# Moving the last steps of five engines behind a jump, and reordering VectorE's tests

**Profile.** One profiled execution on the slowest core, in us unless ns is written; L12 is line 12 of the kernel. 1 busy time (PEld: TensorE's weight loads), 2 busy tenths in 40 slices (PEclk: granted clock), 3 DMA queues, 4 the chain that ended last, 5 costly groups with the idle time before them and its releaser, 6 DMA issues.

```text
span 55.2 us, 1105 instructions; the slowest of 8 cores (53.4 to 55.2 us)
## 1 busy us (share of the span) xinstructions
PE 47.0 (85%) x391; PEld 36.6 (66%) x392; DVE 38.3 (69%) x103; ACT 32.4 (59%) x66; POOL 13.2 (24%) x33
## 2 busy tenths in 40 slices
PE   2999995989999987997919999999999686679920
PEld 2999974866756856883709999888887253237610
DVE  0700889596089199469841988999999999149970
ACT  0900827032399668025924799999999999600520
POOL 4300008998000000400049999200000000000000
DMA  0479999989999999999999999999999999992264
GB/s 0 82 220 288 277 269 322 344 145 89 85 85 90 88 88 74 83 86 93 88 85 83 93 77 74 98 72 87 86 89 80 88 85 81 85 76 15 60 228 107
DMA packets 3752, 6.41 MB, mean 116 GB/s; under 512 B 673, under 2 KB 2209, under 8 KB 3618
## 3 DMA queue, kind: packets, MB, share of 16 engines
q0 software_dynamic: 2592, 3.15, 72.2%
q1 hardware_dynamic: 1008, 3.12, 19.2%
q10 hardware_dynamic: 146, 0.07, 0.6%
HBM read 15.24 MB, written 0.52 MB: 285 GB/s over the span
## 4 chain that ended last, share of the span: by engine, by line
PE 34%; DMA 32%; DVE 18%; POOL 6%; issue 3%; ACT 3%; DVEq 0%
DMA f_w_linear<-wl 32%; PE f_bank L266 11%; PE f_bank L323 7%; PE f_bank L271 4%; PE f_bank L308 4%; PE f_bank L315 3%; POOL f_w_linear L247 3%; PE f_bank L286 3%; DVE f_x L558 2%; DVE f_x_less L555 2%; DVE f_bn L563 2%; DVE f_seen L503 2%; DVE f_xq L572 2%; POOL f_rms L258 2%; DVE f_e L632 2%
## 5 line engine op out<-in xcount | busy, mean ns | idle before, releaser
L351 PE MATMUL f_bank<-f_x_T,f_w_gating 128*128 128x256 fp8e4 (+1 forms) x160 | 14.4, 251 | 0.0
L351 PEld LDWEIGHTS f_bank<-f_x_T,f_w_gating 128*128 128x128 fp8e4 x160 | 13.0, 98 | 1.3
L381 PE MATMUL f_bank<-f_w_linear,f_acts 128*128 128x384 fp8e4 (+1 forms) x64 | 8.2, 274 | 1.9 <-DMA f_w_linear<-wl 1.8
L381 PEld LDWEIGHTS f_bank<-f_w_linear,f_acts 128*128 128x128 fp8e4 x64 | 4.6, 98 | 5.5 <-DMA f_w_linear<-wl 4.0
L323 PE MATMUL f_bank<-s_W,f_h_T 128*128 128x256 f32 x32 | 7.7, 390 | 0.0
L266 PE MATMUL f_bank<-f_idle 128*128 128x128 bf16 x66 | 6.3, 285 | 1.0 <-DVE f_idle L512 1.0
L266 PEld LDWEIGHTS f_bank<-f_idle 128*128 128x128 bf16 x66 | 6.0, 135 | 1.0 <-DVE f_idle L512 1.0
L323 PEld LDWEIGHTS f_bank<-s_W,f_h_T 128*128 128x128 f32 x32 | 5.6, 190 | 1.5 <-DVE f_h_T L548 0.5
L247 POOL DMA_DIRECT2D f_w_gating<-wg x8 | 4.6, 607 | 6.5 <-DMA s_x_t<-x 6.5
L503 DVE SCALAR_TENSOR_TENSOR f_seen<-f_w_gating,f_seen 128x512 uint32<-128x512 uint32 x8 | 5.5, 684 | 0.0
L247 POOL DMA_DIRECT2D f_w_linear<-wl x10 | 5.4, 545 | 0.0
(11 more groups left out here) (93 smaller groups left out, 58.9 us busy)
## 6 DMA issues: line engine op xcount, KB each, us to landing
f_w_gating<-wg POOLq DMA_DIRECT2D x8, 256.0 KB, 17.6
s_x_t<-x SPq DMA_DIRECT2D x2, 512.0 KB, 5.9
s_W<-W SPq DMA_DIRECT2D x1, 1024.0 KB, 11.2
f_w_linear<-wl POOLq DMA_DIRECT2D x3, 192.0 KB, 15.6
s_first<-first SPq DMA_DIRECT2D x1, 546.0 KB, 8.5
out<-f_e SPq DMA_DIRECT2D x2, 192.0 KB, 2.0
f_w_linear<-wl POOLq DMA_DIRECT2D x2, 96.0 KB, 17.4
f_w_linear<-wl POOLq DMA_DIRECT2D x3, 64.0 KB, 17.9
```

Of the source, the lines that this page charges most:

```text
L351: mm = pe.matmul(dst[j % 2][:, i * OWN + r0:i * OWN + r1], w[:, g, k, i * P:(i + 1) * P], x_T[:, k, r0:r1], start=(k == 0), stop=(k == KD ...
L381: mm = pe.matmul(y_ps[c * OT + t], acts8[:, k, t * P:(t + 1) * P], w8_linear[c][:, k, :], start=(k == 0), stop=(k == HB - 1))
```

**Old kernel.**

| what | value |
|---|---|
| median of 3 runs | 56.29 us (56.11 to 57.02) |
| the profiled execution, its own time | 56.61 us |
| its span on the slowest core (core 4) | 55.2 us |
| spans of the eight cores | 53.4 to 55.2 us |
| PE busy | 47.0 us (85%) |
| VectorE (DVE) busy | 38.3 us (69%) |
| ScalarE (ACT) busy | 32.4 us (59%) |
| GpSimd (POOL) busy | 13.2 us (24%) |
| core 4, share of DMA f_w_linear<-wl in the chain that ended last | 32% |

**Computes.**

```python
x = x + xattn(ctx_512, layernorm(x), W0, a_self0, a_neigh0, b0, W1, a_self1, a_neigh1, b1)
x = x + ffn(layernorm(x), w_gating, w_linear)

def ffn(x, w_gating, w_linear):
    gate_value = gelu(dot8(x, w_gating[0]))        # dot8: fp8 inputs
    activations = gate_value * dot8(x, w_gating[1])
    return dot8(activations, w_linear)             # 2048 x 512
```

**Modification.** All engines now end their fast program with an unconditional jump to a block `ends`, which is placed behind the general program. The hints belong to this jump. In `ends` stand the last two additions, the step that makes `bad`, TensorE's products that sum the flag, the last two stores, the flag itself, the wait for it, and the conditional branch; `done` follows directly. GpSimd waits for the last sums ahead of its jump. On VectorE the halving of `seen` moves ahead of l3, the tests of the squares ahead of l4, and `bad` behind the last two additions. The no-ops in `done` go.

```diff
@@ -195,6 +195,7 @@
         squared = sem("squared")
         y_ready = sem("y_ready")
         out_ready = sem("out_ready")
+        big_ready = sem("big_ready")
         bad_ready = sem("bad_ready")
         bad_summed = sem("bad_summed")
 
@@ -205,6 +206,12 @@
                 return w8_gating[:, i, :], wg_loaded[i]
             k, n, c = WL_PARTS[i]
             return w8_linear[c][:, k:k + n, :].rearrange("p k d -> p (k d)"), wl_loaded[i]
+        def store(engine, i):
+            t, c0, c1 = Y_PARTS[i]
+            engine.wait_ge(out_ready, i + 1)
+            engine.dma_start(T["out"][t * P:(t + 1) * P, c0:c1], out_t[:, t, c0:c1]).then_inc(stored, 16)
 
         def sync_program(sp):
             def load_x(i):
@@ -216,9 +223,11 @@
             sp.dma_start(W1[:, :, :], T["W1"]).then_inc(W1_loaded, 16)
             announce(sp)
             sp.wait_ge(wl_loaded[STORE_PIECE], 16)
-            for i, (t, c0, c1) in enumerate(Y_PARTS[:-1]):
-                sp.wait_ge(out_ready, i + 1)
-                sp.dma_start(T["out"][t * P:(t + 1) * P, c0:c1], out_t[:, t, c0:c1]).then_inc(stored, 16)
+            for i in range(OT):
+                store(sp, i)
+        def sync_end(sp):
+            store(sp, OT)
 
         def gpsimd_program(pool):
             G = nc.gpsimd
@@ -258,6 +267,7 @@
             G.tensor_tensor(rms[:, :], mean_squares[:, :], half[:, 0:NT], ALU.pow).then_inc(rms_ready, 1)
             for piece in pieces[EARLY_LOADS:]:
                 load_weights(piece)
+            pool.wait_ge(y_ready, len(Y_PARTS))
 
         def tensor_program(pe):
             def keep_warm(n, free_bank):
@@ -383,6 +393,7 @@
                     if first + n == HB:
                         mm.then_inc(y_ready, 1)
 
+        def tensor_end(pe):
             pe.wait_ge(bad_ready, 1)
             pe.matmul(ok_ps[0:1, 0:1], bad[:, 0:1], ones[:, 0:1], start=True, stop=False)
             for i in range(LATE):
@@ -475,9 +486,15 @@
                 act.wait_ge(loaded, 16)
                 act.wait_ge(squared, PAIRS // 2 + i)
                 A.activation(square[:, 0, 0:values.shape[1]], values, ACT.Square, accum_out=late_sumsq[:, i:i + 1]).then_inc(squared, 1)
-            t, c0, c1 = Y_PARTS[-1]
-            act.wait_ge(out_ready, len(Y_PARTS))
-            act.dma_start(T["out"][t * P:(t + 1) * P, c0:c1], out_t[:, t, c0:c1]).then_inc(stored, 16)
+        def scalar_end(act):
+            store(act, OT + 1)
+        def add_rows(dve, i):
+            t, c0, c1 = Y_PARTS[i]
+            dve.wait_ge(y_ready, i + 1)
+            nc.vector.tensor_tensor(out_t[:, t, c0:c1], y_ps[i], x1[:, t, c0:c1], ALU.add).then_inc(out_ready, 1)
 
         def vector_program(dve):
             V = nc.vector
@@ -625,31 +642,31 @@
                 V.tensor_copy(acts8[:, s * PAIR:(s + 1) * PAIR, :].rearrange("p k n -> p (k n)"), act16[:, s % 2, :],
                               saturate=True).then_inc(acts_ready, 1)
 
-            def add_rows(i):
-
-                t, c0, c1 = Y_PARTS[i]
-                dve.wait_ge(y_ready, i + 1)
-                V.tensor_tensor(out_t[:, t, c0:c1], y_ps[i], x1[:, t, c0:c1], ALU.add).then_inc(out_ready, 1)
-
             see(f"g{PAIRS - 1}")
-            for i in range(5):
+            for i in range(3):
                 see(f"l{i}")
             halve_seen(256)
+            see("l3")
             dve.wait_ge(squared, PAIRS // 2)
             step(V.tensor_scalar(ok[:, NT:], sumsq[:, :], SQUARES_MAX, None, ALU.is_lt))
             step(V.tensor_reduce(ok_min[:, :], ok[:, :], AX.X, ALU.min))
             mark(V.tensor_scalar(known_bad[:, :], ok_min[:, :], -BAD, BAD, ALU.mult, ALU.add))
-            add_rows(0)
-            add_rows(1)
+            see("l4")
+            add_rows(dve, 0)
+            add_rows(dve, 1)
             for piece in ("l5", "l6"):
                 dve.wait_ge(weights(piece)[1], 16)
             see_words(w8_linear[1][:, 0:8, :].rearrange("p k d -> p (k d)"))
             see("l7")
-            step(V.tensor_reduce(big[:, :], seen[:, 0:256], AX.X, ALU.max))
+            V.tensor_reduce(big[:, :], seen[:, 0:256], AX.X, ALU.max).then_inc(big_ready, 1)
+        def vector_end(dve):
+            V = nc.vector
+            add_rows(dve, 2)
+            add_rows(dve, 3)
+            dve.wait_ge(big_ready, 1)
             V.scalar_tensor_tensor(out=bad[:, :], in0=big[:, :], scalar=BIG_SCALE, in1=known_bad[:, :],
                                    op0=ALU.mult, op1=ALU.add).then_inc(bad_ready, 1)
-            add_rows(2)
-            add_rows(3)
             dve.wait_ge(bad_summed, 1)
             V.tensor_scalar(bad_flag[0:1, 0:1], ok_ps[0:1, 0:1], SQUARES_MAX, 0.5, ALU.is_lt, ALU.is_lt).then_inc(flag_ready, 1)
 
@@ -658,6 +675,14 @@
         tensor_program(nc.tensor)
         scalar_program(nc.scalar)
         vector_program(nc.vector)
+    def ends():
+        sync_end(nc.sync)
+        tensor_end(nc.tensor)
+        scalar_end(nc.scalar)
+        vector_end(nc.vector)
+    return ends
 
 
 def dense_program(nc, T, S, sem, stored):
@@ -1003,22 +1028,24 @@
 
             hints.append((engine, engine.mark_branch_hint_location()))
 
-        fast_program(nc, T, S, sem, bad_flag, flag_ready, stored, announce)
-        for engine in engines:
-            engine.wait_ge(flag_ready, 1)
-        redo = nc.values_load(bad_flag[0:1, 0:1], min_val=0, max_val=1,
-                              skip_runtime_bounds_check_because="VectorE writes the result of a comparison, 0 or 1")
+        ends = fast_program(nc, T, S, sem, bad_flag, flag_ready, stored, announce)
         for engine, far in hints:
-            engine.br_cond(redo > 0, "redo", "done").branch_hint(far)
+            engine.br("ends").branch_hint(far)
         with nc.body("redo"):
             for engine in engines:
                 engine.wait_ge(stored, 16 * FAST_STORES)
             nc.all_engine_barrier()
             dense_program(nc, T, S, sem, stored)
             nc.br("joined")
+        with nc.body("ends"):
+            ends()
+            for engine in engines:
+                engine.wait_ge(flag_ready, 1)
+            redo = nc.values_load(bad_flag[0:1, 0:1], min_val=0, max_val=1,
+                                  skip_runtime_bounds_check_because="VectorE writes the result of a comparison, 0 or 1")
+            for engine in engines:
+                engine.br_cond(redo > 0, "redo", "done")
         with nc.body("done"):
-            for engine in (nc.scalar, nc.vector, nc.tensor, nc.gpsimd):
-                engine.nop()
             nc.sync.wait_ge(stored, 16 * FAST_STORES)
             nc.br("joined")
         nc.switch_bb("joined")
```

**Estimate beforehand.** The prediction took the last store's issue and landing on the slowest core to set the end. 56.29 us less 0.53 for earlier additions plus 0.1 for the jumps gave about 55.85 us, range 55.3 to 56.6.

**Effect.** The edit cost 2.6% of the run time.

The changed kernel took 57.59 us (57.45 to 57.72, 4 runs) against 56.20 us (55.94 to 57.02, 4 runs), a ratio of 1.0264 with an interval of 1.0212 to 1.0315. The forecast was 55.85 us. In the profiled executions seven of its eight cores span 55.0 to 56.1 us, one 53.5 us; before, they spanned 53.4 to 55.2 us. The granted clock is not behind it: on core 6, the slowest, it is 1.00 until 52.5 us, by when the last sums are made, and 0.84 only behind them.

A forecast was written before the change was run, and what follows sets the result against it.

The forecast's parts named there:

- the landing of the last store: End of the slowest core: ScalarE's store issued at about 52.97 us lands at 54.67, taking about 1.7 us as before.
- The earlier additions: VectorE on the slowest core: last additions start at 52.45 us instead of 52.99, a gain of 0.53 us.
- The flag's path: bad at about 52.95 us, flag still at 53.6, SyncE at its last wait at 54.3, ahead of the store's landing.
- The price of the jumps: The engines' jumps into the end block, VectorE's in a 0.3 us wait: 0.1 us subtracted from the gain.
- The rival that the prediction named: Code of `ends` late at ScalarE's jump before its store: 1.5 us instead of break-even 0.6 gives 57.2 us; slower had 0.08.

The follow-up runs named there:

- the jump alone: Changed kernel with VectorE's old order: bad ahead of the last two additions, halving and square tests behind l4; 59.72 us, ratio 1.0361 to the kernel before.
- the reorder alone: Kernel before with only VectorE's new order, all engines still branching behind the flag; 57.22 us, ratio 0.9948 to the kernel before.
- all jumps early: Changed kernel with every engine's jump moved forward, e.g. SyncE and GpSimd behind their last load, TensorE ahead of l2; 63.88 us, ratio 1.1076.
- TensorE's jump alone early: Changed kernel with only TensorE's jump moved ahead of weight piece l2; 63.87 us against 57.70 for the kernel before.
- TensorE's jump behind its sum: Changed kernel with only TensorE's jump moved behind its sum for the flag; 57.95 us, ratio 1.0247 to the kernel before.
- the jump behind the stores: Changed kernel with the jump behind additions, stores, bad, TensorE's sum and flag; GpSimd waits for the flag before jumping; 57.77 us, ratio 1.0267.

**Why the prediction was wrong.**

**The main cause.** The jump ahead of the last steps moved the fetching of code into the last stores. Four packets of code (three of 8 KB, one of 16 KB) follow a jump by 1 to 2.5 us. Before, the only far branch came behind the flag, and they started when the last store had landed (55.22 us against 55.19 on the slowest core). After the change they ran from 53.3 to 54.9 us, behind a store issued at 52.35. Of this store's 144 packets 36 came late, that is more than 1.35 us behind its issue, where before all had started by 1.30 us; it landed in 3.7 us instead of 1.7. With the jump alone the kernel was slower by 3.6% (1.8 to 5.5%), with the reorder alone faster by 0.5% (0.1 to 0.9%). The late packets follow the number of packets of code near the stores: none gave none (the kernel before, and seven cores with the reorder alone, on one of which ten packets came 0.1 us late); one gave nine (the eighth core, and with all jumps early, where it was eight on one core); three gave 12 to 27 (TensorE's jump alone early); four gave 18 to 36 (the change, the jump alone, and TensorE's jump behind its sum). With the jump behind the stores four packets came just after them, and three cores had nine late packets, five none.

**The step that failed** is the landing of the last store. It was to go out at 52.97 us and land at 54.67, and these 1.7 us were carried over from the kernel before as a constant. They became 3.7 us. Corrected by the slowest cores, the sum is +2.0 us for the landing and -0.5 us for the earlier issue, 1.5 us; measured are 57.59 - 56.20 = 1.39 us.

**The earlier additions were right.** The forecast took the last additions to start at the end of the last sums, 0.53 us sooner. They did: on the slowest core VectorE now waits 0.20 us for TensorE ahead of them. Run alone this part gave 0.3 us (0.5% of the time) where 0.5 us were forecast for the slowest core; on the cores where VectorE had no waits it was said to give less.

**The flag's path was right.** It was to stay ahead of the store. After the change SyncE is through its branch at 53.76 us and then waits 2.3 us for the stores.

**The price of the jumps was put in the wrong place.** 0.1 us was taken off the gain as time of the engines. Four engines' jumps take 47 to 76 ns indeed. TensorE's takes 1.17 us on the slowest core, which delays the sum for the flag by some 0.3 us, off the path. The real price lay on the DMA engines.

**The rival that the prediction named was another one.** By it the code would come late at ScalarE's jump and hold up the issue of the last store. Its 57.2 us come near the 57.59, but that is luck: ScalarE didn't wait, and issued its store 0.52 us after the last additions began, as before.

The Trainium skill, "DMA: Bandwidth & Descriptors", section "Queues, rings and completion order", states that each DMA engine goes round its queue rows and "drains a whole packet" from one before it switches. The counts of late packets agree in so far as there is never more than one share of nine for each packet of code. The length of the hold does not follow from it: with the jump behind the stores one packet of code took 0.3 to 2.0 us, and the share that was late on three cores had been due before any of them was recorded.

**What to carry to other kernels.**

A taken far branch sends out DMA traffic 1 to 2.5 us later, which shows in the profile only as queues of kind "instruction". Ask where it lands, and put such a branch where nothing urgent is in the DMA queues when the packets come. Behind the issue of the last store, branches 0.65 us or more away left it alone on all 8 cores of the kernel before, and those 0.1 to 0.6 us away harmed it on three of eight, in one profiled execution each. How far ahead of the stores a jump would be safe, no run here shows: when it was made during the load of the weights, TensorE stood still for it. A landing time read in one arrangement is not a constant; if a change moves any other transfer next to it, look at the packets by queue.

**What the runs showed of the hardware that was not expected.**

- One late share decides. With the jump behind the stores three cores had 9 of 144 packets late and spans some 2 us longer than the other five.
- It happens without a jump as well: with the reorder alone one core of eight fetched 16 KB of TensorE's code, in sequence, as its stores ran, and its store landed in 3.1 us in place of 1.6 to 2.0.
- A hinted jump is not free on TensorE: 0.73 to 1.51 us after the change, 0.33 to 0.44 us with the jump behind the stores (0.39 to 0.48 us for the last branch before), and 7.04 us when it was made while weights filled the DMA engines to 93.6%. The Trainium skill, "Runtime: NRT & Kernel Launch", section "Instruction fetch mechanics", states that a taken branch out of the loaded window forces a fetch by DMA before execution goes on. TensorE's 7.04 us agree; the 47 to 76 ns of the other engines' hinted jumps show no such stall. It also gives 16 KiB as the size of the blocks that are fetched; TensorE's packets are 16 KB here, the other engines' 8 KB.
- Which DMA engine each packet took is not in the records. That one packet of code holds one engine is read from the counts (36, 27, 9). Why the hold lasts up to 2 us, why it can begin before the packet's record, and why five engines jump but four packets are recorded, stays open.
